# A graph layer on one core: node tiles fixed at 128 rows, two gathered columns of every third chunk moved to TensorE's one-hot products, VectorE's work in another order

## The chip, the core and the metric

The kernel runs on one core of a Trainium2 chip. The core has five engines that run side by side and meet at semaphores: TensorE (PE; matmuls, with the weight load PEld beside it), VectorE (DVE), ScalarE (ACT), GpSimd (POOL), which here makes the descriptors of indirect DMAs, and SyncE (SP), which issues plain loads. The metric is device time in microseconds, lower is better.

## The reference

```python
ea = edge_attr @ W_edge.T + b_edge                      # 100000 x 96, edges sorted by dst
msg = jax.nn.relu(x[src] + ea)
aggr = jax.ops.segment_sum(msg, dst, num_segments=6250)
h = (1.0 + eps) * x + aggr
h = jax.nn.relu(h @ W1.T + b1)
h = h @ W2.T + b2
out = _layernorm(x + h, axis=-1)                        # 6250 x 96
```

All is float32. Since edges are sorted by dst, 1024 edges in a row reach at most 96 neighbouring nodes with these inputs.

## The kernel before

Edges are done in 98 chunks, 97 of 1024 (128 partitions x 8 columns, `K`) and a last one of 672 (112 x 6). For each chunk TensorE transposes the edge attributes (`turn_attr`, L791), ScalarE copies them to SBUF (`copy_half`, L410), TensorE projects them (`project`, L803), VectorE adds the gathered rows x[src] in two halves (`add_half`, L572), ScalarE applies relu (L419), and TensorE sums the messages of the chunk before with a one-hot of dst into a window of 96 nodes (`sum_window`, L856), which VectorE adds into `sums_t` (`add_window`, L629). `sums_t` starts as (1 + eps) x, transposed by TensorE (L760).

The rows x[src] come in two ways. Most columns are one indirect DMA each on GpSimd (L357, 128 rows of 384 bytes into `x_src`, which has six slots; the gather of chunk t waits for the adds of chunk t - 6). The last column of two chunks in three comes from TensorE instead. Chunks go in groups of three (`GROUP`), and while group g is worked on, the two columns of group g + 1 are looked up: their indices are loaded once more (`side_idx`) and cast (`take_side`, L581), widened by two transposes (`widen_side`, L811), offset (`offset_side`, L586), and for each of 49 blocks of nodes VectorE writes a one-hot of 128 x 256 (`make_hots`, L607) and TensorE multiplies both halves with the block's rows of x, held as three bf16 pieces that add up to the float32 value (`gather_side`, L822), into one PSUM sum per column. `join_side` (L592) adds the three pieces and writes the column to `x_src`. The one-hots rotate through 14 buffers (`ONEHOTS`). 31 groups are looked up so, 62 columns; GpSimd does the other 720.

The node stage follows each chunk: the chunk's window of 96 nodes goes through both layers on TensorE (`hidden` L830, `output` L862), gets x added from a window that is loaded again (`x_win`), is normalized (`residual` L648 to L655 on VectorE, `root` L432 on ScalarE, `norm` L659 and L663) and stored. Windows overlap, so a row may be computed and stored twice, the later one being complete. That is 98 passes of 96 nodes.

Each engine runs its own program in the order in which it is written, `one_window` of that engine for step t, and semaphores hold it where it needs another. VectorE's step: join the old group and take the new indices (first chunk of a group), normalize window t - 3, one-hot of dst for chunk t - 1, some one-hot blocks, the two adds of chunk t, more blocks, the window add of chunk t - 1, the residual of t - 2. TensorE's step: transposes, the widening (first chunk of a group), some blocks, projection, `hidden`, more blocks, the window sum of chunk t - 1, `output`.

## Time and profile before

| | |
|---|---|
| median of 3 runs | 944.44 us (944.34 to 947.45) |
| the profiled execution, its span | 945.69 us, 943.9 us |
| TensorE busy, weight load | 838.2 us (89%), 744.5 us (79%) |
| VectorE busy | 635.2 us (67%) |
| ScalarE busy | 251.9 us (27%) |
| GpSimd busy | 687.7 us (73%), 720 gathers |
| mean granted TensorE clock | 0.977 of full |

The span runs from the first to the last instruction of the profiled execution. Its parts have different limits: about 44 us of loads and preparation, then the chunks, then what is left of the last one. An instruction's row gives its start in us from the span's start, and its duration; in pipelined engines the next one starts before the last is over, so the distance of two starts tells more than a duration. "Idle before" is what its engine stood still just ahead of it, and for whom.

### The profile page before, as it was taken

How to read it: one execution, taken by the hardware profiler on the slowest of the kernel's cores; microseconds unless marked ns; L12 is line 12 of the kernel's file. 1: busy time of each engine (PE TensorE's matmuls, PEld its weight loads, DVE VectorE, ACT ScalarE, POOL GpSimd, SP SyncE). 2: the span in 40 equal slices, each digit the busy share in tenths (PEclk: the TensorE clock that was granted, in tenths of full speed). 3: DMA queues.
4: the chain of work that ended last, by engine and by line, in shares of the span. 5: the costliest groups of instructions: out<-in, count | busy, mean ns of one | idle time of the engine just before them, and what ended most of it. 6: DMA issues, size and time to landing. Idle time of an engine off the chain costs nothing.

```text
span 943.9 us, 24347 instructions
## 1 busy us (share of the span) xinstructions
PE 838.2 (89%) x7458; PEld 744.5 (79%) x7458; DVE 635.2 (67%) x2684; ACT 251.9 (27%) x603; POOL 687.7 (73%) x729
## 2 busy tenths in 40 slices
PE   4299999999999999999999999999999999999984
PEld 2187888888888888888888888888888888888873
DVE  7756666667666666767666676666667676666753
ACT  4122222323222232322223232222323222232331
POOL 7777777777777777777777777777777777777730
PEclk9589999999999999999999999999999999999997
DMA  8133434344343434434343443434344343434410
GB/s 257 38 79 81 99 84 101 83 101 99 84 101 81 100 82 101 99 85 101 83 102 83 101 99 84 101 83 102 83 101 98 85 101 83 101 82 101 94 35 16
DMA packets 101169, 86.70 MB, mean 92 GB/s; under 512 B 76386, under 2 KB 76386, under 8 KB 101044
## 3 DMA queue, kind: packets, MB, share of 16 engines
q0 software_dynamic: 23040, 35.40, 18.1%
q1 hardware_dynamic: 54688, 39.60, 15.3%
q10 hardware_dynamic: 23316, 10.15, 4.3%
q8 instruction: 64, 1.05, 0.5%
q14 instruction: 61, 0.50, 0.2%
HBM read 81.46 MB, written 3.61 MB: 90 GB/s over the span
## 4 chain that ended last, share of the span: by engine, by line
PE 76%; DVE 16%; issue 5%; DVEq 1%; DMA 1%; ACT 0%; ACTq 0%
PE side_ps L822 40%; PE win L856 14%; PE ep L803 13%; PE tp L791 6%; DVE hot L607 3%; DVE side_off L586 1%; PE node_ps L830 1%; DVE x_src L592 1%; PE node_ps L862 1%; DVE y L663 1%; DVE stats L652 1%; DVE res L648 1%; DVE dst_rel L617 1%; DVE left L532 1%; DVE left L528 1%
## 5 line engine op out<-in xcount | busy, mean ns | idle before, releaser
L357 POOL DMA_INDIRECT x_src<-in_x,src_idx x720 | 686.9, 954 | 220.3 <-issue 217.9
L822 PE MATMUL side_ps<-pieces,hot 128*128 128x288 bf16 (+1 forms) x3038 | 401.6, 288 | 29.8 <-DVE hot L607 29.7
L822 PEld LDWEIGHTS side_ps<-pieces,hot 128*128 128x128 bf16 (+1 forms) x3038 | 295.3, 98 | 104.8 <-DVE hot L607 34.8
L607 DVE TENSOR_SCALAR hot<-side_off 128x256 bf16<-128x256 int16 x1488 | 235.7, 247 | 4.7 <-PE side_ps L822 3.6
L803 PE MATMUL ep<-w_edge_t,attr_t 97*128 97x96 f32 x1564 | 190.0, 275 | 5.2 <-ACT attr_t L410 5.2
L803 PEld LDWEIGHTS ep<-w_edge_t,attr_t 97*128 97x128 f32 x1564 | 184.6, 193 | 8.0 <-ACT attr_t L410 6.4
L629 DVE TENSOR_TENSOR sums_t<-sums_t,win 96x96 f32 x98 | 24.6, 251 | 213.5 <-PE win L856 213.5
L432 ACT ACTIVATE std<-mean_var,ln_eps 96x1 f32<-96x1 f32 x98 | 28.9, 295 | 489.3 <-DVE mean_var L655 489.3
L856 PE MATMUL win<-onehot,msg 128*96 128x96 f32 x1564 | 149.6, 249 | 0.0
L856 PEld LDWEIGHTS win<-onehot,msg 128*96 128x96 f32 x1564 | 145.1, 166 | 2.4
L410 ACT ACTIVATE attr_t<-tp 96x512 f32<-96x512 f32 x196 | 103.6, 576 | 33.0 <-PE tp L791 33.0
L572 DVE TENSOR_TENSOR msg<-ep,x_src 128x384 f32<-128x384 f32 x196 | 101.9, 546 | 6.0 <-PE ep L803 3.5
L791 PE MATMUL tp<-ident,attr 128*96 128x128 f32 (+1 forms) x782 | 102.6, 274 | 3.6 <-issue 3.6
L622 DVE TENSOR_TENSOR onehot<-node_ps,dst_rel 128x768 f32<-128x768 f32 x98 | 93.7, 956 | 10.5 <-DVE dst_rel L617 0.5
L419 ACT ACTIVATE msg<-msg 128x384 f32<-128x384 f32 x196 | 90.6, 513 | 0.0
L791 PEld LDWEIGHTS tp<-ident,attr 128*96 128x96 f32 (+1 forms) x782 | 85.5, 127 | 4.1 <-issue 3.9
L426 ACT ACTIVATE hid_t<-node_ps,b_col 96x96 f32<-96x96 f32 x98 | 33.1, 337 | 149.7 <-PE node_ps L830 149.7
L811 PE MATMUL side_ps<-ident,side_f 128*128 128x128 f32 x62 | 13.6, 301 | 27.4 <-DVE side_f L581 27.4
L830 PE MATMUL node_ps<-sums_t,w_t 96*96 x196 | 33.7, 253 | 3.9 <-DVE onehot L622 3.2
L659 DVE RECIPROCAL rstd<-std 96x1 f32<-96x1 f32 x98 | 15.3, 156 | 32.4 <-ACT std L432 31.9
L663 DVE TENSOR_SCALAR y<-res,mean_var,rstd 96x96 f32<-96x96 f32 x98 | 32.7, 334 | 3.9 <-DVE rstd L659 0.3
L811 PEld LDWEIGHTS side_ps<-ident,side_f 128*128 128x128 f32 x62 | 6.2, 137 | 34.9 <-DVE side_f L581 34.9
(65 smaller groups left out, 299.4 us busy)
## 6 DMA issues: line engine op xcount, KB each, us to landing
attr<-in_edge_attr SPq DMA_DIRECT2D x97, 384.0 KB
x_src<-in_x,src_idx POOLq DMA_INDIRECT x720
x_win<-in_x ACTq DMA_DIRECT2D x98, 36.0 KB
out<-y ACTq DMA_DIRECT2D x98, 36.0 KB
x_rows<-in_x ACTq DMA_DIRECT2D x4, 576.0 KB, 7.1
src_idx<-in_src SPq DMA_DIRECT2D x97, 4.0 KB
dst_idx<-in_dst SPq DMA_DIRECT2D x97, 4.0 KB
side_idx<-in_src SPq DMA_DIRECT2D x31, 12.0 KB
```

What stands on the lines that cost most here:

```text
L357: nc.gpsimd.indirect_dma_start(out=x_src[0:pc, s, k, :], out_offset=None, in_=x, in_offset=bass.IndirectOffsetOnAxis(ap=src_idx[s][0:pc, k ...
L410: nc.scalar.activation(attr_t[h][0:F, :].rearrange("f (k p) -> f k p", p=P)[:, 0:n, 0:pc], tp[h][0:F, :].rearrange("f (k p) -> f k p", p=P ...
L419: nc.scalar.activation(half, half, ACT.Relu).then_inc(relued, 1)
L572: nc.vector.tensor_tensor(msg[s % 2][0:pc, k0:k1, :], ep[h][0:pc, 0:(k1 - k0) * F].rearrange("p (k f) -> p k f", f=F), x_src[0:pc, s, k0:k ...
L607: nc.vector.tensor_scalar(to[:], side_off[:], float(b), None, ALU.is_equal).then_inc(hot_made, 1)
L622: nc.vector.tensor_tensor(onehot[0:pc, 0:kc, :], col_f[0:pc, 0:W].unsqueeze(1).to_broadcast([pc, kc, W]), dst_rel[0:pc, 0:kc].unsqueeze(2) ...
L663: nc.vector.tensor_scalar(y[j][:], res[j][:], mean_var[j][:, 0:1], rstd[j][:, 0:1], ALU.subtract, ALU.mult).then_inc(y_ready, 1)
L791: last = nc.tensor.transpose(tp[h][0:F, c:c + pc], attr[s][0:pc, k, :], ident[0:pc, 0:pc])
L803: last = nc.tensor.matmul(ep[h][0:pc, j * F:j * F + F], attr_t[h][:, j * P:j * P + pc], w_edge_t[:], start=True, stop=True)
L822: last = nc.tensor.matmul(side_ps[:, c, 0:PIECES * F], hot[hot_slot(s, b)][0:at, c, :], pieces[0:at, b, :, :], start=(b == 0), stop=(b == XT))
L830: nc.tensor.matmul(hid[0:F, 0:W], w1_t[:], sums_t[:, bass.ds(node, W)], start=True, stop=True).then_inc(hid_done, 1)
L856: last = nc.tensor.matmul(win[0:F, 0:W], msg[s % 2][0:pc, k, :], onehot[0:pc, k, :], start=(k == 0), stop=(k == kc - 1))
```

## The change

- Groups become pairs: of every third chunk (3, 6, ..., 96; `paired`, 32 of them) the two last columns come from TensorE, 64 columns; GpSimd does 718. The indices are read from `src_idx` itself, and `side_idx` goes. Pair i is looked up during the three chunks before its own, eight or nine blocks after the transposes and as many after the projection of each (`after_turn`, `after_project`).
- Every block of nodes has its own one-hot buffer (`hots`), so a block waits only for the same block of the pair before. A block is now 128 nodes in a row, and x is loaded that way, 384 bytes at a time.
- Widened indices go to PSUM beside the window (`side_src` in `win_ps`) instead of beside the pair's sum. So the widening waits for the window add before it, and the window sum after it waits until VectorE has read the indices.
- The node stage has 49 fixed tiles of 128 nodes. Tile j follows window 2j + 3, by when no later chunk can reach it, at every second step (`node_of`). The residual comes from `x_rows`; `x_win` goes.
- `dst_rel` and `onehot` are doubled, and VectorE makes the one-hot of chunk t in step t, not that of t - 1. Its other work is ordered anew, as the diff shows.
- The last chunk's first four gathers have a semaphore of their own, so its first half can be added before the rest is in.
- In the preparation the split of x into pieces is interleaved with the check of the windows; steps are unrolled on SP as well.

The diff, cut; lines taken out are left away where the functions above show them.

```diff
-GROUP = 3
 TAKEN = 2
+PAIRS = 32
 PIECES = 3
-ONEHOTS = 14
+BATCH = 7
 LN_EPS = 1e-5
...
+    FIRST_PAIR = 3
+    paired = [FIRST_PAIR + (i * (LAST - 1 - FIRST_PAIR)) // (PAIRS - 1) for i in range(PAIRS)]
...
+    after_turn, after_project = {}, {}
+    for i, c in enumerate(paired):
+        begin = paired[i - 1] if i else 0
+        parts = 2 * (c - begin)
+        cut = [TILES * n // parts for n in range(parts + 1)]
+        for n in range(parts):
+            (after_project if n % 2 else after_turn)[begin + n // 2] = (i, cut[n], cut[n + 1])
...
+        return KL if t == LAST else (K - TAKEN if t in pair_of else K)
...
+    def begun_at(t):
+        return pair_of[t + 1] + 1 if t + 1 in pair_of and pair_of[t + 1] + 1 < PAIRS else None
...
+    def node_of(t):
+        if t >= LAST:
+            return TILES - 2 + (t - LAST)
+        return t // 2 - 2 if t >= 4 and t % 2 == 0 else None
...
-        side_off = sb("side_off", [P, TAKEN, P], I16)
-        hot = [sb(f"hot{j}", [P, TAKEN, P], BF16) for j in range(ONEHOTS)]
+        side_off = [sb(f"side_off{m}", [P, TAKEN, P], I16) for m in range(2)]
+        hots = sb("hots", [P, TILES, TAKEN, P], BF16)
...
+        side_src = win_ps[:, 2 * P:(2 + TAKEN) * P]
...
-            x_by_row = x[0:P * XT, :].rearrange("(p j) f -> p j f", j=XT)
+            x_by_tile = x[0:P * XT, :].rearrange("(j p) f -> p j f", p=P)
...
+                    landed = last_gathered if t == LAST and k < HALF else gathered[s]
...
+                c = paired[i]
+                dve.wait_ge(src_loaded[c % SLOTS], 16 * uses(c))
+                if i >= 1:
+                    dve.wait_ge(side_wide, i)
+                nc.vector.tensor_copy(side_f[:], src_idx[c % SLOTS][:, K - TAKEN:K]).then_inc(side_taken, 1)
+            def offset_side(i):
+                dve.wait_ge(side_wide, i + 1)
+                nc.vector.tensor_scalar(side_off[i % 2][:].rearrange("p c e -> p (c e)"), side_src, row_f[:, 0:1], None,
+                                        ALU.subtract).then_inc(side_offset, 1)
+            def make_hots(blocks):
+                i, low, high = blocks
+                dve.wait_ge(side_offset, i + 1)
+                if i >= 1:
+                    dve.wait_ge(hot_summed, (i - 1) * TILES + high)
+                for b in range(low, high):
+                    at = tile_rows(b)
+                    nc.vector.tensor_scalar(hots[0:at, b, :, :], side_off[i % 2][0:at, :, :], float(P * b), None,
+                                            ALU.is_equal).then_inc(hot_made, 1)
+            def join_side(i):
+                dve.wait_ge(hot_summed, (i + 1) * TILES)
+                nc.vector.tensor_reduce(
+                    x_src[:, paired[i] % SLOTS, K - TAKEN:K, :],
+                    side_ps[:, :, 0:PIECES * F].rearrange("p c (h f) -> p c f h", f=F), AX_X, ALU.add
+                ).then_inc(side_ready, 1)
...
+                if t == LAST:
+                    dve.wait_ge(last_gathered, 16 * HALF)
+                else:
+                    dve.wait_ge(gathered[t % SLOTS], gathered_by(t))
+                if t >= 2:
+                    dve.wait_ge(window_summed, (t - 1) * windows)
+                add_half(t, 0)
+                if t == LAST:
+                    dve.wait_ge(gathered[t % SLOTS], gathered_by(t))
+                if t in pair_of:
+                    dve.wait_ge(side_ready, pair_of[t] + 1)
+                add_half(t, 1)
...
+                j, before = node_of(t), node_of(t - 1)
+                begun = begun_at(t)
+                if t >= 1:
+                    node = dve.value_load(chunk_base_i[0:1, t - 1:t], min_val=0, max_val=TAIL)
+                if begun is not None:
+                    take_side(begun)
+                if t < CHUNKS:
+                    take_dst(t, chunk_base[:, t:t + 1], dst_rel[t % 2])
+                    if t >= 2:
                         dve.wait_ge(window_summed, t - 1)
+                    dve.wait_ge(dst_taken, t + 1)
+                    make_onehot(t, t % 2)
+                if before is not None and t < CHUNKS:
+                    norm(before)
+                if t in after_project:
+                    make_hots(after_project[t])
+                if t < LAST:
+                    add_chunk(t, 1)
+                if begun is not None:
+                    offset_side(begun)
+                if t + 1 in after_turn:
+                    make_hots(after_turn[t + 1])
+                if t + 1 in pair_of:
+                    join_side(pair_of[t + 1])
+                if t >= 1:
+                    dve.wait_ge(window_summed, t)
+                    if t >= 2:
                         dve.wait_ge(window_added, t - 1)
                     add_window(node)
+                if j is not None:
+                    residual(j)
+                if t >= LAST:
+                    norm(j)
+                if t == LAST:
+                    add_chunk(t, 1)
...
+            def sum_hots(blocks):
+                i, low, high = blocks
+                for b in range(low, high):
+                    if b == 0 and i >= 1:
+                        pe.wait_ge(side_ready, i)
+                    if (b - low) % BATCH == 0:
+                        pe.wait_ge(hot_made, i * TILES + min(b + BATCH, high))
+                    at = tile_rows(b)
+                    for c in range(TAKEN):
+                        last = nc.tensor.matmul(side_ps[:, c, 0:PIECES * F], hots[0:at, b, c, :],
+                                                pieces[0:at, b, :, :], start=(b == 0), stop=(b == XT))
+                    last.then_inc(hot_summed, 1)
...
+            def messages(t, windows):
+                if t < CHUNKS:
+                    turn_attr(t)
+                begun = begun_at(t)
+                if begun is not None:
+                    if t >= 2:
+                        pe.wait_ge(window_added, (t - 1) * windows)
+                    widen_side(begun)
+                if t in after_turn:
+                    sum_hots(after_turn[t])
+                if t < CHUNKS:
+                    project(t)
+            def one_window(t):
+                messages(t, 1)
+                j = node_of(t)
+                if j is not None and t < LAST:
+                    pe.wait_ge(window_added, summed_by(j))
+                    pe.wait_ge(onehot_made, t + 1)
+                    hidden(j)
+                if t in after_project:
+                    sum_hots(after_project[t])
+                if t >= 1:
+                    pe.wait_ge(relued, 2 * t - 1 if t == CHUNKS else 2 * t)
+                    if t >= 2:
+                        pe.wait_ge(window_added, t - 1)
+                    pe.wait_ge(onehot_made, t)
+                    pe.wait_ge(side_offset, offsets_by(t))
+                    sum_window(t - 1, onehot[(t - 1) % 2])
+                if t >= LAST:
+                    pe.wait_ge(window_added, summed_by(j))
+                    pe.wait_ge(onehot_made, CHUNKS)
+                    hidden(j)
+                if j is not None:
+                    output(j)
```

How the change moves instructions, first on GpSimd: the gathers of chunks 3, 4 and 5 (`src_idx3` to `src_idx5` are the slots), and the first one of chunk 6. Before:

```order
L357 DMA x_src<-in_x,src_idx3 128x96 [waits src_loaded3]
L357 DMA x_src<-in_x,src_idx3 128x96 x7
L357 DMA x_src<-in_x,src_idx4 128x96 [waits src_loaded4]
L357 DMA x_src<-in_x,src_idx4 128x96 x6
L357 DMA x_src<-in_x,src_idx5 128x96 [waits src_loaded5]
L357 DMA x_src<-in_x,src_idx5 128x96 x6
L357 DMA x_src<-in_x,src_idx0 128x96 [waits src_loaded0,added]
```

After:

```order
L302 DMA x_src<-in_x,src_idx3 128x96 [waits src_loaded3]
L302 DMA x_src<-in_x,src_idx3 128x96 x5
L302 DMA x_src<-in_x,src_idx4 128x96 [waits src_loaded4]
L302 DMA x_src<-in_x,src_idx4 128x96 x7
L302 DMA x_src<-in_x,src_idx5 128x96 [waits src_loaded5]
L302 DMA x_src<-in_x,src_idx5 128x96 x7
L302 DMA x_src<-in_x,src_idx0 128x96 [waits src_loaded0,added]
```

8, 7 and 7 gathers became 6, 8 and 8: 22 in three chunks both times.

TensorE, from the last chunk of a group (`hot` or `hots` are the blocks' one-hots, `side_f` the indices that are widened) into the next group. Before:

```order
L791 MATMUL tp<-ident,attr 96x128 x8
L822 MATMUL side_ps<-pieces,hot 128x288 x16
L803 MATMUL ep<-w_edge_t,attr_t 128x96 x8
L830 ISA
L830 MATMUL node_ps<-sums_t,w_t 96x96
L822 MATMUL side_ps<-pieces,hot 128x288 x32
L856 MATMUL win<-onehot,msg 96x96 x8
L862 MATMUL node_ps<-w_t,hid_t 96x96
L867 TENSOR_LOAD chunk_base_i
L867 ISA x2
L791 MATMUL tp<-ident,attr 96x128 x8
L811 MATMUL side_ps<-ident,side_f 128x128 x2
```

After:

```order
L720 MATMUL tp<-ident,attr 96x128 x8
L741 MATMUL win_ps<-ident,side_f 128x128 x2
L755 MATMUL side_ps<-pieces,hots 128x288 x16
L733 MATMUL ep<-w_edge_t,attr_t 128x96 x8
L774 MATMUL node_ps<-sums_t,w_t 96x128
L755 MATMUL side_ps<-pieces,hots 128x288 x18
L765 MATMUL win_ps<-onehot,msg 96x96 x8
L781 MATMUL node_ps<-w_t,hid_t 128x96
L720 MATMUL tp<-ident,attr 96x128 x8
L755 MATMUL side_ps<-pieces,hots 128x288 x16
```

The widening moved from the first chunk of the next group to the last of this one, and the next group's blocks begin right behind its first transposes.

VectorE around the same place. Before, from the join of the old group on:

```order
L592 TENSOR_REDUCE x_src<-side_ps 128x2x96 [waits hot_summed]
L581 CAST side_f<-side_idx 128x2 [waits side_wide,side_loaded1]
L675 TENSOR_LOAD chunk_base_i
L675 ISA x2
L659 RECIPROCAL rstd<-std 96x1 [waits std_ready]
L663 TENSOR_SCALAR y<-res,mean_var,rstd 96x96 [waits stored,rstd_ready]
L617 TENSOR_SCALAR dst_rel<-dst_idx,chunk_base 128x8 [waits dst_loaded5]
L622 TENSOR_TENSOR onehot<-node_ps,dst_rel 128x768 [waits dst_taken,window_summed]
L586 TENSOR_SCALAR side_off<-side_ps,first 128x256 [waits side_wide]
L607 TENSOR_SCALAR hot<-side_off 128x256 [waits hot_summed,side_offset]
```

After, from the taking of the new indices to the join:

```order
L496 CAST side_f<-src_idx 128x2 [waits side_wide,src_loaded0]
L557 TENSOR_SCALAR dst_rel<-dst_idx,chunk_base 128x8 [waits dst_loaded2]
L563 TENSOR_TENSOR onehot<-node_ps,dst_rel 128x768 [waits dst_taken,window_summed]
L512 TENSOR_SCALAR hots<-side_off 128x256 [waits side_offset]
L512 TENSOR_SCALAR hots<-side_off 128x256 x7
L512 TENSOR_SCALAR hots<-side_off 106x256
L534 TENSOR_TENSOR msg<-ep,x_src 128x384 [waits projected,window_summed,gathered2]
L534 TENSOR_TENSOR msg<-ep,x_src 128x384 [waits projected]
L501 TENSOR_SCALAR side_off<-win_ps,row_f 128x256 [waits side_wide]
L512 TENSOR_SCALAR hots<-side_off 128x256 [waits hot_summed,side_offset]
L512 TENSOR_SCALAR hots<-side_off 128x256 x7
L518 TENSOR_REDUCE x_src<-side_ps 128x192 [waits hot_summed]
```

The indices are taken a chunk earlier, their offset stands behind the two adds of that chunk, and the first eight blocks of the new pair come ahead of the join of the old one.

## Rows read from the trace of the kernel before

**Rows 1.** The page: busy us, granted clock in 40 slices, chain by engine.

```profile
PE 838.2 (89%) x7458; PEld 744.5 (79%) x7458; DVE 635.2 (67%) x2684; ACT 251.9 (27%) x603; POOL 687.7 (73%) x729
...
PEclk9589999999999999999999999999999999999997
...
PE 76%; DVE 16%; issue 5%; DVEq 1%; DMA 1%; ACT 0%; ACTq 0%
```

**Rows 2.** Groups by line, GpSimd: line, operation, count, busy us, mean ns, idle.

```profile
L357 POOL DMA_INDIRECT x_src<-in_x,src_idx x720 | 686.9, 954 | 220.3 <-issue 217.9 <-DMA src_idx<-in_src 2.4
```

**Rows 3.** Timeline of GpSimd: start us, duration us, line, operation, idle before.

```profile
2.64 1.11 POOL L357 DMA_INDIRECT x_src<-in_x,src_idx  x1 [1.18 <-DMA src_idx<-in_src]
...
18.40 1.29 POOL L357 DMA_INDIRECT x_src<-in_x,src_idx  x1 [0.30 <-issue]
...
62.32 0.94 POOL L357 DMA_INDIRECT x_src<-in_x,src_idx  x1 [0.30 <-issue]
63.56 0.94 POOL L357 DMA_INDIRECT x_src<-in_x,src_idx  x1 [0.30 <-issue]
...
907.74 0.93 POOL L357 DMA_INDIRECT x_src<-in_x,src_idx  x1 [0.30 <-issue]
```

**Rows 4.** Timeline of TensorE in one group (a float32 matmul counts twice).

```profile
502.56 1.52 PE L856 MATMUL win<-onehot,msg 128*96 128x96 f32 x16
503.92 0.33 PE L862 MATMUL node_ps<-w_t,hid_t 97*96 97x96 f32 x2
504.09 1.04 PE L791 MATMUL tp<-ident,attr 128*96 128x128 f32 x8
504.96 2.12 PE L822 MATMUL side_ps<-pieces,hot 128*128 128x288 bf16 x16
506.93 1.92 PE L803 MATMUL ep<-w_edge_t,attr_t 97*128 97x96 f32 x16
508.68 0.33 PE L830 MATMUL node_ps<-sums_t,w_t 96*96 x2
...
516.24 0.43 PE L811 MATMUL side_ps<-ident,side_f 128*128 128x128 f32 x2 [0.90 <-DVE side_f L581]
516.51 1.92 PE L803 MATMUL ep<-w_edge_t,attr_t 97*128 97x96 f32 x16
...
519.62 2.13 PE L822 MATMUL side_ps<-pieces,hot 128*128 128x288 bf16 x16 [1.01 <-DVE hot L607]
```

**Rows 5.** Timeline of TensorE: chunks 0, 93 and 97 begin; the last window.

```profile
43.92 1.93 PE L791 MATMUL tp<-ident,attr 128*96 128x128 f32 x8 [3.63 <-issue]
...
899.92 1.04 PE L791 MATMUL tp<-ident,attr 128*96 128x128 f32 x8
...
922.30 0.74 PE L791 MATMUL tp<-ident,attr 112*96 112x112 f32 x6
...
930.99 0.63 PE L830 MATMUL node_ps<-sums_t,w_t 96*96 x2 [3.19 <-DVE onehot L622]
931.41 2.13 PE L856 MATMUL win<-onehot,msg 112*96 112x96 f32 x12
```

**Rows 6.** Timeline of VectorE: chunk 0's second add; one-hots and adds; last normalization.

```profile
49.68 0.56 DVE L572 TENSOR_TENSOR msg<-ep,x_src 128x384 f32<-128x384 f32 x1 [1.08 <-PE ep L803]
...
518.40 1.28 DVE L607 TENSOR_SCALAR hot<-side_off 128x256 bf16<-128x256 int16 x8
519.61 1.01 DVE L572 TENSOR_TENSOR msg<-ep,x_src 128x384 f32<-128x384 f32 x2
...
937.54 0.32 DVE L663 TENSOR_SCALAR y<-res,mean_var,rstd 96x96 f32<-96x96 f32 x1
```

**Rows 7.** By stretch: engines' busy us, then granted clock, DMA share, GB/s.

```profile
53.00:56.00 3.00, 3.00 (x24) 2.59 (x23) 0.92 (x7) 1.90 (x4) 2.16 (x3) 0.89 0.64 161
931.00:934.00 3.00, 2.86 (x16) 2.62 (x16) 0.32 (x2) 0.34 (x1) 0.00 (x0) 0.50 0.05 12
909.30:909.60 0.30, 0.30 (x6) 0.30 (x5) 0.17 (x1) 0.00 (x0) 0.00 (x0) 1.00 0.62 143
```

More of the change, by code:

```diff
@@ L88, in grouped @@
-    def grouped(group, low=1):
-        return not isinstance(group, int) or low <= group < GROUPS
-    def made_before(group, block):
-        return group * BLOCKS + (block - BLOCKS)
-    def hot_slot(s, block):
-        return (s // GROUP * BLOCKS + block) % ONEHOTS
-    def first_block(r):
-        return sum(BEFORE_ADD[0:r]) + sum(AFTER_ADD[0:r])
-    def steps(eng, step, last):
-        for t in range(SLOTS):
-            step(t, t, 1)
-        with eng.Fori(1, ROUNDS) as i:
-            for s in range(SLOTS):
-                step(i * SLOTS + s, s, i + 1)
-        for t in range(ROUNDS * SLOTS, last):
-            step(t, t % SLOTS, t // SLOTS + 1)
@@ L114, in once @@
-    def once(eng, step, last):
-        for t in range(last):
-            step(t, t % SLOTS, t // SLOTS + 1)
-    def all_nodes(eng, node_pass, v0):
-        node_pass(v0, 0, 0)
-        node_pass(v0 + 1, 1, W)
-        with eng.Fori(1, PAIRS) as q:
-            for j in range(2):
-                node_pass(q * 2 + (v0 + j), j, q * (2 * W) + j * W)
-        for w in range(2 * PAIRS, NB):
-            node_pass(v0 + w, w % 2, min(w * W, TAIL))
+    assert XREST > 0 and XGROUPS * HALF == XT and XT % SPLIT == 0 and PART % SPLIT == 0 and PART * PARTS == XT
@@ new lines, in shape_of, with uses, gathered_by, offsets_by @@
+    def shape_of(t):
+        return (PL, KL) if t == LAST else (P, K)
+    def pooled(t):
+        return KL if t == LAST else (K - TAKEN if t in pair_of else K)
+    def uses(t):
+        return t // SLOTS + 1
+    def gathered_by(t):
+        return 16 * sum(pooled(u) for u in range(t % SLOTS, t + 1, SLOTS)) - (16 * HALF if t == LAST else 0)
+    def begun_at(t):
+        return pair_of[t + 1] + 1 if t + 1 in pair_of and pair_of[t + 1] + 1 < PAIRS else None
+    def offsets_by(t):
+        return 1 + sum(1 for u in range(t + 1) if begun_at(u) is not None)
@@ L253, in build_gnn @@
         window_added = sem("window_added")
-        x_win_loaded = [sem(f"x_win_loaded{j}") for j in range(2)]
         hid_done = sem("hid_done")
@@ L307, in _ @@
             load_rest(0)
-            for s in range(1, SLOTS):
-                load_src(s)
-                if s < TURNS:
-                    load_side(s * GROUP * CHUNK, s)
+            for t in range(1, SLOTS):
+                load_src(t)
             load_rest(1)
@@ new lines, in join_side @@
+            def join_side(i):
[4 more added lines that the diff above has]
+                ).then_inc(side_ready, 1)
+            take_side(0)
+            for g in range(SPLITS - 2, SPLITS):
+                part_x(g)
+            offset_side(0)
+            make_hots(after_turn[0])
@@ L852, in sum_window @@
-            def sum_window(t, s):
+            def sum_window(t, hot):
                 pc, kc = shape_of(t)
                 for k in range(kc):
-                    last = nc.tensor.matmul(win[0:F, 0:W], msg[s % 2][0:pc, k, :], onehot[0:pc, k, :],
+                    if t == LAST and k == HALF:
+                        pe.wait_ge(relued, 2 * t + 2)
+                    last = nc.tensor.matmul(win, msg[t % 2][0:pc, k, :], hot[0:pc, k, :],
                                             start=(k == 0), stop=(k == kc - 1))
@@ L878, in all_windows, with hidden, output @@
-            def all_windows(t, s, uses):
-                messages(t, s, uses)
-                if within(t, 1, CHUNKS + 1):
+            def hidden(j):
+                if j >= 1:
+                    pe.wait_ge(res_ready, j)
+                n = tile_rows(j)
+                nc.tensor.matmul(hid[:, 0:n], w1_t[:], sums_t[:, j * P:j * P + n],
+                                 start=True, stop=True).then_inc(hid_done, 1)
+            def output(j):
+                n = tile_rows(j)
+                pe.wait_ge(hid_ready, j + 1)
+                nc.tensor.matmul(mlp[0:n, :], hid_t[:, 0:n], w2_t[:], start=True, stop=True).then_inc(mlp_done, 1)
```

723 lines of the change are left out of this document (284 added, 439 removed).

## The prediction, made before the changed kernel ran

> **What bounds the kernel now.** I read the busy shares and the chain that ended last, then GpSimd by itself, then one group of three chunks on TensorE. TensorE is busy 89% of the span and holds 76% of the chain [rows 1], and a reader could stop there. But GpSimd has only one kind of work, 720 indirect gathers of 128 rows of x, and its 220 us of idle time is `issue`, 218 us, against 2.4 us of real waiting [rows 2]. Gathers start 1.25 us apart (62.32, 63.56); the first starts at 2.64, the last at 907.74 [rows 3], over at 908.7. So GpSimd runs without a pause for 906 of 944 us. It is a second bound, 35 us below the first, and the kernel cannot end before it.
>
> TensorE's bound is a loop with small stalls. From the starts in [rows 4]: a chunk's transposes take 0.87 us, its projection 1.75, its window sum 1.36, each of two node matmuls 0.17, and 16 one-hot matmuls 1.97, 0.123 each. A group of three chunks is 3 x 4.32 = 12.96, its 98 one-hot matmuls 12.05, the widening of indices 0.27 (516.24 to 516.51): 25.3 us of work. The 31 groups take (899.92 - 43.92) / 31 = 27.6 us each [rows 5]. The difference is two waits for VectorE, 0.90 before the widening and 1.01 before the first one-hots, with their lead-ins. A group holds 22 gathers, 27.5 us of GpSimd: the two engines are matched, and TensorE trails because it began at 43.92 and has five chunks to do after its groups.
>
> **The change part by part.** *GpSimd.* 64 columns go to TensorE instead of 62, so 718 gathers: -2 x 1.25 = -2.5, end of the last at 906.2. Its first wait for a message buffer comes at chunk 6. Chunk 3 now has 6 gathers instead of 8, chunks 4 and 5 have 8 instead of 7, so 46 gathers are before it, as now: 62.32 [rows 3]. VectorE's adds of chunk 0, which it waits for, are over at 50.2 [rows 6]. That is 12 us of cover; if it is gone, each us late is a us at the end.
>
> *TensorE.* 98 pairs of node matmuls become 49 pairs for 128 nodes. A wide one costs between 0.17, as now, and 0.22, a transpose of 128 columns (0.87 / 4), so 1.02 per group falls to about 1.5 x 0.39 = 0.59. One-hots per group stay 98, and there are 32 groups, not 31. Work per group: 25.3 - 0.4 = 24.9. The waits: 14 rotating one-hot buffers become one home per block, and VectorE makes the next group's first eight blocks before it joins the old sum, so the 1.01 goes. The 0.90 stays in part: the widening needs side_f, which VectorE takes after the residual of a node tile, and that tile now comes in every second chunk. I take half, 0.45, with 0 and 1.9 (both waits stay) as ends. New is that the window sum of a group's third chunk waits until VectorE has read the widened indices out of the same bank, and this read stands behind that chunk's adds. With the gathers in, adds and read end 1.0 + 0.5 us after the projection [rows 6], and TensorE has 18 one-hots, 2.2 us, to do first: covered.
>
> If TensorE alone set the end: start 43.92, 32 groups of P, one chunk without one-hots (899.92 to 922.30 are four: 5.6 each), and from there as now, 943.9 - 922.30 = 21.6 [rows 5]. That is 71.1 + 32 P. P = 24.9 + 0.45 = 25.3 gives 881; P = 24.9 gives 868, P = 26.8 gives 929.
>
> *VectorE.* 49 chains of residual, statistics and normalization go; 49 one-hot blocks come at a spacing of 0.16 (eight in 1.28 [rows 6]), 8 us. At 67% busy [rows 1] it has room.
>
> *So the bound moves.* TensorE needs 25.3 per group and GpSimd 27.5; TensorE trails by some 35 us and gains 2.2 per group, so after about 16 of 32 groups it is on GpSimd's heels and waits for gathers. From there GpSimd sets the pace, and what is saved on TensorE is not seen. The end is a sum from the last gather: 906.2 + landing + tail.
>
> *Landing.* After the last issue ended at 908.7 the DMA engines moved 143 GB/s for 0.3 us at 909.3 to 909.6 [rows 7], 43 KB, where a gather is 49 KB. So 1.0 us, data in at 907.2.
>
> *Tail.* The last chunk's second half needs an add (at most 0.5: two take 1.01 [rows 6]), a relu (I put 0.5) and four matmul passes of the window sum: twelve took 2.13 at the slow clock [rows 5], so 0.6. Ahead of that add VectorE normalizes node tile 47, which hangs on chunk 96: gathers in at 906.2 - 7.5 + 1.0 = 899.7, then 1.0 + 0.5, a window sum of 1.4 (full clock) to 2.6, and 4.3 as below: done at 906.9 to 908.1, so the add waits 0 to 0.9, and I take 0.9. From the end of the last window sum, 931.41 + 2.13, to the end of the last normalization, 937.54 + 0.32, it is 4.3 now, and another 6.0 to the end of the span. Sum: 907.2 + 0.5 + 0.5 + 0.6 + 0.9 + 4.3 + 6.0 = **920.0 span**. The profiled execution took 945.69 with a span of 943.9, 1.8 around it, and the median of the runs, 944.44, is 1.25 below it: 920.0 + 1.8 - 1.25 = **920.5 us**.
>
> *Start and loads.* x comes in rows of 384 bytes instead of runs of 12 rows. From below that costs nothing; from above the load takes twice as long and VectorE begins up to 8 us later. Both lie within the 12 us of cover, and TensorE then has time to catch up. The x_win loads vanish, and SP's index loads for GpSimd keep their place ahead of the other loads. Gathers took up to 1.29 us beside VectorE's splitting of x (18.40 [rows 3]); the first 46 average 1.30. The same splits run in the new kernel, so I leave that as it is. The Trainium skill ("SBUF — State Buffer", on the shared port pair) says that VectorE in a two-port mode locks GpSimd out while it makes descriptors. The long gathers beside the casts agree; at 0.94 us beside runs of one-hots there is no such price, so it adds nothing to the sum.
>
> **The rivals.** *1. The stalls stay: slower.* The widening now shares a bank with the window sum, so it waits for an add of VectorE, the window sum waits for VectorE's read, and that read stands behind adds that wait for gathers. If these hand-offs, in a group's third chunk, cost TensorE what the old two did, P stays 27.6: 71.1 + 32 x 27.6 = 954.3, a median of **954.8**, slower because there is one group more. It decides from P = 27.3, 2.4 us of stall per group. For: both waits of now are between the same two engines. Against: VectorE has 2 us less to do per group, and makes the one-hots earlier. 8%.
>
> *2. The clock.* Once GpSimd sets the pace, TensorE idles 2.6 us per group, in gaps of up to 2 before the widening and that window sum. With gaps of 0.90 and 1.01 in each group now, the granted clock stays at nine tenths or more [rows 1]; after a gap of 3.19 [rows 5] it was 0.50 [rows 7], 1.2 GHz, and at the start it rose to 2.4 at 53 to 56, some 9 us after TensorE began its chunks. One such fall costs 9 / 2 = 4.7 us of TensorE. In each group it would make P 29.6, but then TensorE is behind and has no gap to fall in. So it delays the end by up to 4.7: **921 to 926**. The Trainium skill ("TensorE: Matmul & The Clock Gate", on oscillation) tells of a kernel whose clock fell anew in each step at the wait for its data. No run here shows that yet. 8%.
>
> *3. GpSimd waits at the start.* If VectorE's first adds come over 12 us later, GpSimd's first waits for buffers are real and shift all that follows: at 20 us later the end is 8 later, **928.5**. 5%.
>
> *4. Nothing to see.* P is 26.9 to 27.3, the new waits eat what was saved: **932 to 945**. 5%.
>
> **How the numbers follow.** Forecast, GpSimd sets the end, 915 to 925: 74%. Its width: gathers after the first 46 average 1.256 instead of 1.249, 4 us that may come to 0 or 8, and landing and tail +-2. Rival 1 has 8%, 2 has 8%, 3 and 4 have 5% each. The range takes in the forecast and rivals 2 and 3: **914 to 932**. A measurement of this kernel can tell about 0.5%, 4.7 us, from no change. Faster 0.87, same 0.05, slower 0.08.
>
> **What would show it.** GpSimd: 718 gathers, 1.25 apart, no wait between them, the last over at 904 to 908; a gather that waits for VectorE's add speaks for rival 3. VectorE: from about the middle of the run waits for gathers just ahead of its adds, which it has not now. TensorE: a smaller busy share, the 1.01 before the one-hots gone, gaps of 1 to 2 us per group at the third chunk's window sum or the widening, clock 1.00; 0.50 in the middle means rival 2. The chain that ended last should pass mostly through GpSimd or its DMAs. The forecast is wrong if TensorE's groups take over 27 us in the first half of the run.

## The result and the profile after

The changed kernel takes 924.56 us (median of 4 runs, 923.98 to 925.11), the kernel before 945.68 beside it: a ratio of 0.9775 [0.9754, 0.9797], 21 us less. The profiled span is 922.8 where 920.0 was forecast. The median lies 1.8 above that span: the 1.25 that I took off because the median of before lay below its profiled execution was an accident of three runs. So of the 4.1 us between 920.5 and 924.56, 1.25 is that correction, and 2.8 is in the span.

The page of the kernel after: TensorE's and GpSimd's busy time, the granted clock in 40 slices, the chain that ended last (against [rows 1]).

```profile
PE 831.8 (90%) x7362; PEld 739.7 (80%) x7362; DVE 601.5 (65%) x2489; ACT 223.7 (24%) x505; POOL 683.8 (74%) x726
...
PEclk9799999999999999999999999999999999999995
...
POOL 46%; PE 31%; issue 16%; DVE 4%; DMA 1%; DVEq 1%; ACT 0%; POOLq 0%; ACTq 0%
```

The chain went 76% through TensorE before; now 46% are GpSimd's gathers and 16% the `issue` time between them. TensorE is as busy as before, so its busy share says nothing of which engine is the bound; the chain does. By groups of instructions (line, engine, operation, count, busy us, mean ns, idle before and what ended it):

```profile
L755 PE MATMUL side_ps<-pieces,hots 128*128 128x288 bf16 (+1 forms) x3136 | 417.0, 286 | 0.0
...
L302 POOL DMA_INDIRECT x_src<-in_x,src_idx x718 | 683.1, 951 | 219.9 <-issue 217.6 <-DMA src_idx<-in_src 1.4 <-DVE msg L534 0.9
...
L765 PE MATMUL win_ps<-onehot,msg 128*96 128x96 f32 x1564 | 151.7, 251 | 26.1 <-DVE side_off L501 23.3 <-ACT msg L352 2.8
...
L534 DVE TENSOR_TENSOR msg<-ep,x_src 128x384 f32<-128x384 f32 x196 | 103.1, 551 | 149.5 <-DMA x_src<-in_x,src_idx 116.4 <-PE ep L733 32.2 <-issue 0.8
```

GpSimd has 718 gathers and still no real wait (2.3 us, against [rows 2]). TensorE's wait ahead of the one-hots (1.01 per group in [rows 4]) is gone: 0.0 idle. VectorE waits 116.4 us for gathers ahead of its adds, 43 times, the first at 440 us. Two stretches, TensorE, weight load, VectorE, ScalarE, GpSimd busy, then granted clock, DMA share, GB/s:

```profile
300.00:400.00 100.00, 97.62 (x880) 87.54 (x878) 69.03 (x290) 26.06 (x60) 75.87 (x80) 1.00 0.37 92
...
600.00:700.00 100.00, 91.14 (x813) 80.63 (x811) 62.02 (x264) 23.97 (x55) 75.61 (x81) 1.00 0.34 84
```

In the first half TensorE has no air (97.6), in the second it has (91.1); GpSimd does 80 or 81 gathers in both. The widenings, one per group, show it: from 60.60 to 471.47 they come every 25.68 us (16 intervals), from 499.79 to 856.78 every 27.46 (13 intervals), which is 22 gathers of 1.248. TensorE in one group after the catch-up, start and duration in us:

```profile
699.99 1.57 PE L765 MATMUL win_ps<-onehot,msg 128*96 128x96 f32 x16 [1.89 <-DVE side_off L501]
...
720.13 0.40 PE L741 MATMUL win_ps<-ident,side_f 128*128 128x128 f32 x2 [1.20 <-DVE side_f L496]
720.37 2.12 PE L755 MATMUL side_ps<-pieces,hots 128*128 128x288 bf16 x16
...
727.53 1.57 PE L765 MATMUL win_ps<-onehot,msg 128*96 128x96 f32 x16 [1.07 <-DVE side_off L501]
```

and VectorE beside it:

```profile
725.97 1.02 DVE L534 TENSOR_TENSOR msg<-ep,x_src 128x384 f32<-128x384 f32 x2 [3.03 <-DMA x_src<-in_x,src_idx]
726.91 0.47 DVE L501 TENSOR_SCALAR side_off<-win_ps,row_f 128x256 int16<-128x256 f32 x1
```

This is the wait of rival 1 at the place it named, the third chunk's window sum, which stands behind VectorE's read of the indices and so behind adds that wait for gathers. It comes only when TensorE waits for GpSimd anyway, and costs nothing there. The granted clock is 1.00 in every stretch from 100 to 895 us, through these gaps.

The end, GpSimd's last gather, then TensorE, then VectorE:

```profile
903.44 0.93 POOL L302 DMA_INDIRECT x_src<-in_x,src_idx  x1 [0.31 <-issue]
```

```profile
901.21 2.56 PE L733 MATMUL ep<-w_edge_t,attr_t 97*112 97x96 f32 x12 [4.39 <-ACT attr_t L343]
903.56 2.77 PE L765 MATMUL win_ps<-onehot,msg 128*96 128x96 f32 x16
...
911.03 2.24 PE L765 MATMUL win_ps<-onehot,msg 112*96 112x96 f32 x12 [2.77 <-ACT msg L352]
```

```profile
898.54 1.02 DVE L534 TENSOR_TENSOR msg<-ep,x_src 128x384 f32<-128x384 f32 x2 [4.54 <-DMA x_src<-in_x,src_idx]
...
909.63 0.33 DVE L598 TENSOR_SCALAR y<-res,mean_var,rstd 128x96 f32<-128x96 f32 x1
909.87 0.82 DVE L534 TENSOR_TENSOR msg<-ep,x_src 112x384 f32<-112x384 f32 x2
...
916.85 0.33 DVE L598 TENSOR_SCALAR y<-res,mean_var,rstd 106x96 f32<-106x96 f32 x1
```

GpSimd is over at 904.4, but the last chunk's adds begin at 909.87, right behind node tile 47's normalization. That tile's chain is what sets the end: chunk 96's adds at 898.54, the copies and the projection of chunk 97 ahead of its window sum (901.21, at half clock after a wait of 4.39), the window sum at 903.56, the node stage, 909.63.

### The profile page after: what moved, and what is told of

Its sections match the earlier page's. It is cut to its first block, busy times and chain, and to the rows that moved or that the text cites. A ratio compares the mean times of both kernels' runs of the same rounds, so it can differ in the third digit from the quotient of the medians.

```text
span 922.8 us, 21040 instructions
## 1 busy us (share of the span) xinstructions
PE 831.8 (90%) x7362; PEld 739.7 (80%) x7362; DVE 601.5 (65%) x2489; ACT 223.7 (24%) x505; POOL 683.8 (74%) x726
## 4 chain that ended last, share of the span: by engine, by line
POOL 46%; PE 31%; issue 16%; DVE 4%; DMA 1%; DVEq 1%; ACT 0%; POOLq 0%; ACTq 0%
POOL x_src L302 46%; PE side_ps L755 15%; PE ep L733 7%; PE win_ps L765 5%; PE tp L720 2%; DVE left L460 1%; DVE left L456 1%; DMA x_rows<-in_x 1%; PE win_ps L741 1%; PE node_ps L774 0%; DVE pieces L458 0%; DVEq L606 0%; DVE pieces L462 0%; PE node_ps L781 0%; DVE pieces L454 0%
## 5 line engine op out<-in xcount | busy, mean ns | idle before, releaser
L755 PE MATMUL side_ps<-pieces,hots 128*128 128x288 bf16 (+1 forms) x3136 | 417.0, 286 | 0.0
L755 PEld LDWEIGHTS side_ps<-pieces,hots 128*128 128x128 bf16 (+1 forms) x3136 | 307.2, 98 | 71.0 <-DVE hots L512 0.2
L512 DVE TENSOR_SCALAR hots<-side_off 128x256 bf16<-128x256 int16 (+1 forms) x1568 | 254.4, 249 | 1.1
L534 DVE TENSOR_TENSOR msg<-ep,x_src 128x384 f32<-128x384 f32 x196 | 103.1, 551 | 149.5 <-DMA x_src<-in_x,src_idx 116.4
L765 PE MATMUL win_ps<-onehot,msg 128*96 128x96 f32 x1564 | 151.7, 251 | 26.1 <-DVE side_off L501 23.3
L765 PEld LDWEIGHTS win_ps<-onehot,msg 128*96 128x96 f32 x1564 | 145.7, 167 | 32.5 <-issue 27.5
L570 DVE TENSOR_TENSOR sums_t<-sums_t,win_ps 96x96 f32 x98 | 24.3, 248 | 91.0 <-PE win_ps L765 90.7
L365 ACT ACTIVATE std<-mean_var,ln_eps 128x1 f32<-128x1 f32 (+1 forms) x49 | 14.4, 294 | 213.7 <-DVE mean_var L588 201.3
L359 ACT ACTIVATE hid_t<-node_ps,b_col 96x128 f32<-96x128 f32 (+1 forms) x49 | 17.8, 362 | 135.2 <-PE node_ps L774 132.0
L557 DVE TENSOR_SCALAR dst_rel<-dst_idx,chunk_base 128x8 f32<-128x8 int32 x98 | 24.9, 254 | 28.8 <-issue 28.8
L741 PE MATMUL win_ps<-ident,side_f 128*128 128x128 f32 x64 | 13.2, 288 | 25.3 <-DVE side_f L496 25.3
L518 DVE TENSOR_REDUCE x_src<-side_ps 128x192 f32<-128x576 f32 x32 | 24.0, 749 | 1.0 <-PE side_ps L755 0.3
```

Of the source, the lines that this page charges most:

```text
L512: nc.vector.tensor_scalar(hots[0:at, b, :, :], side_off[i % 2][0:at, :, :], float(P * b), None, ALU.is_equal).then_inc(hot_made, 1)
L534: nc.vector.tensor_tensor(msg[t % 2][0:pc, k0:k1, :], ep[h][0:pc, 0:(k1 - k0) * F].rearrange("p (k f) -> p k f", f=F), x_src[0:pc, t % SLO ...
L557: nc.vector.tensor_scalar(to[0:pc, 0:kc], dst_idx[t % SLOTS][0:pc, 0:kc], base[0:pc, :], None, ALU.subtract).then_inc(dst_taken, 1)
L741: last = nc.tensor.transpose(side_src[:, c * P:c * P + P], side_f[:, c:c + 1].to_broadcast([P, P]), ident[:])
L755: last = nc.tensor.matmul(side_ps[:, c, 0:PIECES * F], hots[0:at, b, c, :], pieces[0:at, b, :, :], start=(b == 0), stop=(b == XT))
L765: last = nc.tensor.matmul(win, msg[t % 2][0:pc, k, :], hot[0:pc, k, :], start=(k == 0), stop=(k == kc - 1))
```

## The experiments

Two questions. Which engine sets the time, and by how much is the other ahead? And which of the edits took TensorE from 27.6 us per group to under 26, without which the bound could not have moved?

**GpSimd's work less.** From chunk 9 on each paired chunk has four gathers instead of six. The two columns left out are not computed.

```diff
-        return KL if t == LAST else (K - TAKEN if t in pair_of else K)
+        return KL if t == LAST else ((K - TAKEN if t < 9 else 4) if t in pair_of else K)
```

> Paired chunks from chunk 9 on gather columns 0 to 3 only, so 60 of 718 gathers are left out and columns 4 and 5 of those chunks keep old rows. If GpSimd sets the pace, its last gather ends 75 us earlier (near 829) and TensorE's loop becomes the bound at the 25.7 us per group that it shows in the first half of the changed kernel's run: the last widening moves from 856.8 to about 60.6 + 30 x 25.7 = 831, and the whole comes 26 to 33 us earlier, 891 to 899 us. If TensorE or VectorE set the pace all along, the time stays at 921 to 926.

892.49 us, ratio 0.9438 [0.9403, 0.9474], span 889.6: 33 us below the kernel after. With fewer gathers and nothing else changed the time falls, so GpSimd sets it there. The span is TensorE's own time. Its widenings run from 60.84 to 832.22 in 30 groups, 25.71 each to the end, the pace that the full kernel has in its first half. VectorE no longer waits for gathers:

```profile
L534 DVE TENSOR_TENSOR msg<-ep,x_src 128x384 f32<-128x384 f32 x196 | 106.6, 553 | 61.3 <-PE ep L733 59.8 <-issue 0.8
```

**TensorE's work more**, by 1.3 us per group (the first matmul of each half's projection twice) and by 5.2 (all of them twice); all gathers are done.

```diff
+                        for _ in range(2 if n == 0 and t < 96 else 1):
```

> In every chunk up to 95 two of the eight projection matmuls are done twice (same result): 4 passes of 0.109 us, 0.44 per chunk, 1.3 us per group of three, 42 us in all. If GpSimd sets the pace, a group of TensorE goes from 25.7 to 27.0 us, still under GpSimd's 27.46, and the time grows by 0 to 3 us, to 924 to 928. If TensorE sets the pace, by 42, to 966.

> In every chunk up to 95 all eight projection matmuls are done twice (same result): 1.75 us per chunk, 5.2 per group, 168 in all. That puts TensorE over GpSimd's pace for certain, and tells what TensorE's loop takes by itself: with 25.7 + 5.2 = 30.9 per group the last widening comes at about 60.6 + 30 x 30.9 = 988 and the time at 1055 to 1070. A time under 1050 would mean that part of TensorE's 25.7 was waiting which the longer projection hides; over 1075, that the longer projection makes new waits.

934.23 us (ratio 0.9881 [0.9852, 0.9909], span 932.1) and 1064.51 us (1.1258 [1.1217, 1.1298], span 1062.2). The second is as expected. The first lies between its two forecasts, 9.7 us above the kernel after: one took the added work as wholly hidden, the other none of it. The first of them compared paces, 27.0 against 27.46, and left out that TensorE starts some 35 us behind: gaining 0.46 per group it does not catch up in 32 groups, and the prediction's own formula gives 71.1 + 32 x 27.0 = 935. From e1's span it follows without a formula: TensorE's busy time on the projection is 188.0 us in e1, 230.9 and 359.6 in these two, and

- 889.6 + 42.9 = 932.5, measured 932.1;
- 889.6 + 171.6 = 1061.2, measured 1062.2.

So both are bound by TensorE alone, the span is the later of two ends, 922.8 for GpSimd's way and 889.6 + what is added for TensorE's, and the room between them is 33 us, 1.0 per group. In e2 VectorE waits for `ep`, 99.9 us, and for no gather:

```profile
L534 DVE TENSOR_TENSOR msg<-ep,x_src 128x384 f32<-128x384 f32 x196 | 108.6, 555 | 101.6 <-PE ep L734 99.9 <-issue 1.4
```

**What removed the wait ahead of the one-hots.** The prediction put it down to one home per block and to the join standing behind the first eight blocks. All three kernels below have e1's fewer gathers, so that each us of TensorE is seen. e7a goes back to 14 rotating buffers:

```diff
-        hots = sb("hots", [P, TILES, TAKEN, P], BF16)
+        hots = sb("hots", [P, 14, TAKEN, P], BF16)
-                if i >= 1:
-                    dve.wait_ge(hot_summed, (i - 1) * TILES + high)
+                    if (b - low) % BATCH == 0 and i * TILES + min(b + BATCH, high) > 14:
+                        dve.wait_ge(hot_summed, i * TILES + min(b + BATCH, high) - 14)
```

> e1 (60 gathers less, so that TensorE alone sets the time; the columns left out are not computed) with the one-hots back in 14 rotating buffers, VectorE's new order kept. e1 had a span of 889.6. If the homes removed the 1.01 us wait per group of the kernel before, 32 x 1.0 comes back: 915 to 923. If the order of VectorE's work removed it: 889 to 894.

e7b puts `join_side` ahead of `make_hots` of the next group:

```diff
+                if t + 1 in pair_of:
+                    join_side(pair_of[t + 1])
                 if t + 1 in after_turn:
                     make_hots(after_turn[t + 1])
-                if t + 1 in pair_of:
-                    join_side(pair_of[t + 1])
```

> e1 (60 gathers less, columns left out) with one home per block kept, but VectorE joins the old sum before it writes the next group's first eight one-hots, as before. If that order removed the 1.01 us wait per group, it comes back, 0.8 to 1.0 in each of 32 groups: 915 to 923. If the homes removed it: 889 to 894.

e7c does both:

> e1 (60 gathers less, columns left out) with both undone: 14 rotating buffers and the join first. If these two parts of the change removed the 1.01 us wait, 915 to 923, whichever of them it was or if either one was enough. If it went with the rest of the reordering (node tiles of 128 in every second chunk, which leave VectorE free at that place), 889 to 897.

890.37, 893.5 and 892.87 us, spans 888.3, 891.6 and 891.1 against 889.6. Nothing comes back: the buffers are worth nothing, the order at most 2 us of 32. With both undone TensorE's wait for one-hots is, in the list of waits (total us, times, longest):

```profile
PE side_ps L755 <- DVE hots L512: 0.2, 1, 0.2
```

So my reason falls. That left the node tiles, or the lookup's lead: before, the indices were widened in the group's own first chunk (516.24 in [rows 4]), then came VectorE's one-hot of dst, the offset, the first one-hots at 518.40 [rows 6], and TensorE stood ready for them. The changed kernel widens one chunk ahead. e8 takes that lead back, again on e1. TensorE then does a group's first one-hots behind the projection, as in the kernel before, and VectorE has none to make ahead of the join:

```diff
-        return pair_of[t + 1] + 1 if t + 1 in pair_of and pair_of[t + 1] + 1 < PAIRS else None
+        return pair_of[t] + 1 if t in pair_of and pair_of[t] + 1 < PAIRS else None
...
+                if begun is not None:
+                    offset_side(begun)
+                    make_hots(after_turn[t])
...
-                if t in after_turn:
+                if t in after_turn and begun is None:
                     sum_hots(after_turn[t])
                 if t < CHUNKS:
                     project(t)
+                if begun is not None:
+                    sum_hots(after_turn[t])
```

> e1 (60 gathers less, columns left out, TensorE sets the time at a span of 889.6) with the indices of the next group widened and offset in the group's own first chunk, as the kernel before did, and not one chunk ahead; homes, order of join and node tiles stay. If this lead of one chunk is what removed the 1.01 us ahead of the first one-hots, it comes back in each of 31 groups: 0.7 to 1.1 each, span 911 to 924. If the wait went with the node tiles, which come half as often: 889 to 897.

937.62 us, span 934.8, 45.2 above e1 and more than expected. The wait is back, in 31 groups, by groups of instructions:

```profile
L761 PE MATMUL side_ps<-pieces,hots 128*128 128x288 bf16 (+1 forms) x3136 | 431.6, 294 | 24.3 <-DVE hots L512 24.3
```

TensorE in one of these groups, and the stretch behind the second wait:

```profile
501.69 0.40 PE L747 MATMUL win_ps<-ident,side_f 128*128 128x128 f32 x2 [0.81 <-DVE side_f L496]
501.93 1.92 PE L739 MATMUL ep<-w_edge_t,attr_t 97*128 97x96 f32 x16
504.79 5.53 PE L761 MATMUL side_ps<-pieces,hots 128*128 128x288 bf16 x32 [0.93 <-DVE hots L512]
```

```profile
504.70:507.50 2.80, 2.71 (x12) 1.73 (x13) 2.80 (x17) 0.00 (x0) 2.50 (x2) 0.50 0.38 118
```

Behind a wait of 0.81 and one of 0.93 the granted clock is 0.50, 1.2 GHz: 32 one-hot matmuls take 5.53 us instead of 4.08. Ten groups, 231.92 to 723.21, have rows of 5.43 to 5.54, an eleventh 6.95: 10 x 1.42 + 2.87 = 17 us. With the 24.3 us of wait that is 41 of 45.2. The waits alone don't bring the fall: in four other groups of e8 (one-hots at 124.90, 178.24, 834.38, 887.76) two waits as long are followed by the usual time,

```profile
834.38 4.08 PE L761 MATMUL side_ps<-pieces,hots 128*128 128x288 bf16 x32 [0.93 <-DVE hots L512]
```

and the kernel before waits 0.90 and about 1.0 in its groups with a granted clock of 1.00 in every 100 us from 100 to 900.

So the lead of one chunk is what removed the wait. With the clock's share set aside e8 is 28 us above e1, 0.9 per group, about half of the 1.9 from 27.6 to 25.7. The shorter wait ahead of the widening is about 0.3 of the rest; what the node tiles gave was not measured by itself (0.4 by the prediction's estimate). The lead is in the diff as two `side_off` buffers, indices beside the window in PSUM, and `begun_at`; I had read it as the source of a new wait only.

**The end.** ScalarE takes tile 46's root behind chunk 96's relu, TensorE projects chunk 97 behind the window sum of 96 and around tile 47's output, VectorE adds 97's first half ahead of tile 47's normalization, and ScalarE stores y(47) behind the relu of 97. One of the edits:

```diff
-                if t >= LAST:
-                    norm(j)
                 if t == LAST:
                     add_chunk(t, 1)
+                if t >= LAST:
+                    norm(j)
```

> The whole kernel, with the end in another order. On ScalarE the copies and relus of step 97 come ahead of the root of node tile 46; on TensorE the window sum of chunk 96 and the hidden layer of tile 47 come ahead of the projection of the last chunk; on VectorE the adds of the last chunk come ahead of the normalization of tile 47. If the end is the chain chunk 96, projection of 97, window sum, tile 47, adds of 97, as the trace shows, 3 to 4 us go: 920 to 922. If the last gather's landing sets the end, nothing changes: 924 to 926.

921.55 us (920.89 to 923.77), ratio 0.9753 [0.9727, 0.9778], span 919.1. Its interval overlaps that of the kernel after, though none of its runs is as slow as the fastest of that one, 923.98; what the edit does is read from the rows. TensorE and VectorE at the end:

```profile
901.26 1.60 PE L770 MATMUL win_ps<-onehot,msg 128*96 128x96 f32 x16 [1.51 <-ACT msg L352]
...
907.05 0.99 PE L770 MATMUL win_ps<-onehot,msg 112*96 112x96 f32 x8 [1.51 <-ACT msg L352]
908.73 0.96 PE L770 MATMUL win_ps<-onehot,msg 112*96 112x96 f32 x4 [0.69 <-ACT msg L352]
```

```profile
907.92 0.36 DVE L539 TENSOR_TENSOR msg<-ep,x_src 112x192 f32<-112x192 f32 x1 [1.48 <-DMA x_src<-in_x,src_idx]
```

Window sum 96 starts 2.3 us earlier, though GpSimd happened to end 1.1 later here (905.5), and takes 1.60 instead of 2.77, as the granted clock is 1.00 from 901 to 907 and was 0.50 from 901 to 906.3; only now does the last half wait for its gathers and run by itself. Its add starts 2.4 after GpSimd's end: that is what landing took.

**Columns moved to TensorE.** With 33 us of room on TensorE, e5's end and two more pairs:

```diff
-PAIRS = 32
+PAIRS = 34
```

> The end of e5 and 34 paired chunks instead of 32: four columns more go to TensorE. If the time is the later of GpSimd's end and TensorE's end: GpSimd loses 4 x 1.25 = 5.0 us, span 919.1 - 5.0 = 914.1; TensorE, whose own time was 889.6 in e1, gains two groups' one-hots, 2 x (12.05 + 0.27 + about 0.6 of waits) = 25.8, 915.4. So both meet, span 914 to 917, median 916 to 919, the fastest of all. Rival, where the two engines meet they add their waits (each waits for the other's late pieces): span 920 to 926, no better than e5.

918.0 us (917.04 to 919.18), ratio 0.9712 [0.9692, 0.9733], below that of the kernel after: the fastest of the kernels that do all the work, though its interval and e5's still touch. Span 916.2, GpSimd over at 902.2. The chain is TensorE's again,

```profile
PE 76%; POOL 9%; DVE 6%; issue 5%; DVEq 1%; DMA 1%; ACT 0%; POOLq 0%; ACTq 0%
```

and VectorE waits 11.7 us for gathers instead of 105.4 in e5. The ends have met: GpSimd's side (914.1, estimated from e5's span and four gathers less) and TensorE's (915.4, from e1's and two groups more) both lie within about 2 us of the span.

**Long gathers at the start.** Some gathers last 1.29 us instead of 0.94 while VectorE splits x [rows 3]. e9 does the 39 casts as a maximum of the operand with itself, e10 leaves the subtractions out (both on e5):

```diff
-                nc.vector.tensor_copy(to[:, :, 0, :], of).then_inc(parted, 1)
+                nc.vector.tensor_tensor(to[:, :, 0, :], of, of, ALU.max).then_inc(parted, 1)
```

> e5 (span 919.1) with the 39 casts that split x at the start done as a two-input maximum of the operand with itself, 0.56 us instead of 0.36, same values. If the casts make the gathers beside them long (17 of the first 33 are above 1.0 us, 2.5 us in all): no gather above 1.1, GpSimd's last one 2 to 2.6 us earlier, span 916.5 to 917.5, as long as VectorE's 8 us delay at the start stays within the 12 us of cover. If GpSimd then waits for chunk 0's adds, the gathers are short but the gain goes: span 917 to 923. If the long gathers come from the loads in flight and not from the casts: they stay, span 919.

> e5 (span 919.1) with the subtractions at the start left out: the three pieces of x are three casts of x itself, so the looked-up columns are not what they should be. Between 9 and 46 us e5 has 10 of 28 gathers above 1.0 us, 2.1 us over the usual 0.945 in all; e9, with no cast but 65 operations of two SBUF operands, had 10 of 27, 3.4 us. If only operations with two operands in SBUF make gathers long: none above 1.0 beside the casts, GpSimd's last one some 2 us earlier, span 917. If casts do it too: several long ones while they last (from about 9 to 25 us), 1 to 2 us over, span 918 to 919.

(In e9's expectation "17 of the first 33" is a miscount; e10's count, 10 of 28, is right.) e9: 923.63 us, ratio 0.9788 [0.9771, 0.9804], span 920.8. The long gathers stay, and there is more of it: 3.4 us over 0.945 between 9 and 46 us, against 2.1 in e5. e10: 921.83 us, 0.976 [0.9691, 0.9829], span 920.6, 0.9 us over. GpSimd in e9, then GpSimd and VectorE in e10:

```profile
18.40 1.29 POOL L302 DMA_INDIRECT x_src<-in_x,src_idx  x1 [0.30 <-issue]
19.99 0.94 POOL L302 DMA_INDIRECT x_src<-in_x,src_idx  x1 [0.30 <-issue]
```

```profile
10.45 0.96 POOL L302 DMA_INDIRECT x_src<-in_x,src_idx  x1 [0.30 <-issue]
11.71 0.95 POOL L302 DMA_INDIRECT x_src<-in_x,src_idx  x1 [0.30 <-issue]
```

```profile
10.78 0.35 DVE L458 CAST pieces<-x_rows 128x384 bf16<-128x384 f32 x1
11.05 0.54 DVE L459 CAST pieces<-x_rows 128x384 bf16<-128x384 f32 x1
11.51 0.34 DVE L460 CAST pieces<-x_rows 128x384 bf16<-128x384 f32 x1
```

In e9, where VectorE runs only operations with both operands in SBUF, every second gather is long. In e10, from 10.4 to 18.4, no gather is, though VectorE casts nearly without a pause; there one cast in some four takes 0.54 or more instead of 0.35, about one per gather. Two long gathers are left in e10: 1.10 at 9.05, where the casts begin, and 1.70 at 30.51, where VectorE copies the weights and casts its last pieces. The loads in flight, which e9's expectation named as well, are there in both runs, so by themselves they don't make gathers long. So two engines get in each other's way, and beside casts it is mostly the cast that waits. The page "SBUF — State Buffer" of the Trainium skill (section "Who interferes with whom") says that an operation with two SBUF inputs contends with a GpSimd instruction that reads SBUF, a cast in a two-port mode with any, and that whichever starts first makes the other wait. That both kinds contend agrees with 1.29 in e9 and 0.54 in e10; the order is not borne out by starts alone, as e9's gather of 19.99 begins inside an operation that began at 19.50 and takes 0.94. The prediction had named the casts alone, beside which most gathers keep their time. The end doesn't tell: in e10 gather 46 starts 1.2 us earlier than in e5 (61.23, 62.43), the last one 0.8 later (905.42, 904.58). GpSimd's 718 gathers end 904.4 to 906.5 from run to run, and 1.2 us at the start is lost in that. In e9 chunk 0's adds end at 57.1 instead of 50.5 and GpSimd does not wait for them: at least 6.6 of the 12 us of cover are there.

## Why the prediction was right, and where it was not

**GpSimd becomes the bound: shown.** e1 takes gathers away and 33 us go; e2 adds to TensorE and only what exceeds the room appears. GpSimd ran without a pause, 1.253 apart behind the first 46, and ended at 904.4 instead of 906.2, since that mean was 1.256 before: 1.8 us in my favour.

**TensorE's pace and the catch-up: size nearly right, reason wrong.** Predicted 25.3 per group and a catch-up after about 16 of 32; measured 25.7, VectorE's first wait for a gather at 440 us, in group 16, and TensorE's slower pace from the widening at 471.47 on. The widening's wait is 0.30 or about 0.95 in turn, 0.6 on average where I took 0.45. But "14 rotating one-hot buffers become one home per block, and VectorE makes the next group's first eight blocks before it joins the old sum, so the 1.01 goes" is the step that failed: e7a to e7c undo both and the wait stays away; e8 takes back the lead of one chunk and it returns. The number came out by luck: the wait went, but for another reason. The change happened to contain the lead.

**Landing: too short, without effect.** I took 1.0 from a DMA row. From the end of the last issue to the add it is 2.4 in e5. In the kernel after the data lay ready some 3 us before VectorE came to them.

**Tail: mis-sized by 4.6 us, the largest error.** From GpSimd's end to the end of the span I had 13.8 us; it is 18.4. The wait behind node tile 47 is the term: I let its chain run from chunk 96's gathers through adds, relu, window sum and node stage, and left out what stands ahead of the window sum in the same step, tile 46's root and the copies on ScalarE and the projection of chunk 97 on TensorE. The adds start 5.5 after GpSimd's end instead of 1.9 (+3.6, of which about 1 is the projection at half clock: 2.35 from its start to that of the window sum, where 16 such passes took 1.87 just before), so both halves of chunk 97 come together and twelve passes follow, 2.24 instead of four in 0.6 (+1.6); the two pieces behind are 0.4 shorter each, add and relu 0.2 longer. e5 reorders just this and gains 3.7 of span with a GpSimd that ends 1.1 later: its tail is 13.6. The last chunk's separate semaphore, which I had counted on, brings nothing in the order as written.

**The rivals.** Rival 1's wait exists, 23.3 us in 15 pieces, but only behind the catch-up, where it is free; e1, where TensorE sets the time, has none of it. Rival 2 did not happen in the groups of the changed kernel: the clock is 1.00 from 100 to 895, with gaps up to 2.0. It fell behind the wait of 4.39 at the end, where it is part of the tail. It also fell in e8, at 1.4 us a fall, not 4.7, and there TensorE was the bound, so each fall counted. The Trainium skill ("TensorE: Matmul & The Clock Gate", on oscillation) tells of such falls at waits that recur; e8 shows eleven. That no run had shown one yet was an oversight in the prediction: in the kernel before, behind waits of 0.90 and 1.04, 16 one-hot matmuls at 77.35 took 3.81 us instead of 2.13, at a granted clock of about 0.55. Rival 3 did not happen: chunk 0's adds end at 50.1, as before, and e9, which makes them 6.6 later, has no gather waiting for them either. Rival 4 is refuted by the pace of 25.7.

## What to carry to other kernels

When two engines are nearly matched, measure each one's own end by taking work from the other; the time is the later of the two, and the room between them says how much to move across. For a tail, write down for each engine all that stands ahead of the awaited instruction in the same step, not only its data's chain. And when an edit removes a wait, ask which of its parts moved the producer earlier: here it was starting the lookup one chunk ahead, not more buffers.

## What was not expected of the hardware

Beside VectorE operations with two SBUF operands every second gather on GpSimd takes 1.22 to 1.35 us instead of 0.94 (e9); beside a row of casts they take 0.94 to 0.96, and some casts 0.54 instead of 0.35 (e10). TensorE's clock fell to 0.50 behind two waits of 0.8 to 1.4 us in eleven groups of e8. It stayed at 1.00 behind two like waits in four other groups of e8 and, after the first group, in the kernel before (0.90 and about 1.0), and in the changed kernel with gaps of 1 to 2 us; what tells these apart was not tried.
